# Layer 3 attention: the order of steps on each engine from a table, and each store issued ahead of the previous load

### What does this kernel compute?

```python
B, N, D, NH, MAXLEN = (2, 256, 128, 16, 256)   # the x that it is run on here has shape (4, 1024, 128)
HD = D // NH

def srel_skew(x):
    b, h, n, _ = x.shape
    v = jnp.pad(x, ((0, 0), (0, 0), (0, 0), (1, 0)))
    return v.reshape(b, h, n + 1, n)[:, :, :n, :]
...
qx = split_head(x @ Wq.T)
kx = split_head(x @ Wk.T)
vx = split_head(x @ Wv.T)
ns = jnp.arange(n) + (MAXLEN - n)
ex = rel_embed[ns].reshape(n, NH, HD).transpose(1, 0, 2)
srel = srel_skew(jnp.einsum('bhnd,hmd->bhnm', qx, ex))
inv_dim = 1.0 / np.sqrt(d / NH)
qk = (jnp.einsum('bhnd,bhmd->bhnm', qx, kx) + srel) * inv_dim
mask = 1000000000.0 * jnp.triu(jnp.ones((n, n), dtype=x.dtype), 1)
atten = jax.nn.softmax(qk - mask, axis=-1)
out = jnp.einsum('bhnm,bhmd->bhnd', atten, vx).transpose(0, 2, 1, 3).reshape(b, n, d)
return out @ Wp.T + bp
```

### What does the change do?

SyncE issues the store of quad q + 1 ahead of the load of quad q. The scratch has four slots in place of three, and rows are made four quads ahead of the scores in place of three; bias tiles, tiles of rows and score buffers keep their number. The loops over units become parts (scores or weights, turned, rows), of which each engine takes the next step by the letters of a table: s for scores or weights, t for one chunk of turned weights, v for rows and values. The first letter of a part only starts it. The operations, their shapes and their waits stay. In the diff the three tables are cut to their first line; they go on to the last unit in the same manner.

```diff
--- before.py
+++ after.py
@@ -2432,9 +2432,9 @@
 
 SETS, QUADS, UNITS = B * NG, B * NG * NI, B * NG * NI * JG
 PAIRS = SETS // 2
-R, NS, NR, AHEAD = 3, 3, 2, 3
+R, RS, NS, NR, AHEAD = 3, 4, 3, 2, 4
 WIDE = T
-BEGUN = 16
+BEGUN = 4
 HUGE = 3.0e38
 
 
@@ -2548,16 +2548,16 @@
     nc, act, (e, a, v, g) = k.nc, k.act, att3_lines(k)
     act.wait_ge(e, "rows", quad)
     if quad >= NR:
-        act.wait_ge(k.queue(f"rel_out{(quad - NR) % R}"), quad - NR)
+        act.wait_ge(k.queue(f"rel_out{(quad - NR) % RS}"), quad - NR)
     nc.scalar.copy(s.rows[quad % NR][:], k.ps[:, 6:8].rearrange("p b (j z) -> p (b j) z", j=2)).then_inc(*a.mark("rows", quad))
 
 
 def rel_out_sp(k, s, quad):
-    sp, r, (e, a, v, g) = k.nc.sync, quad % R, att3_lines(k)
+    sp, r, (e, a, v, g) = k.nc.sync, quad % RS, att3_lines(k)
     out = k.queue(f"rel_out{r}")
     k.sp.wait_ge(a, "rows", quad)
-    if quad >= R:
-        k.sp.wait_ge(k.queue(f"rel_back{r}"), quad - R)
+    if quad >= RS:
+        k.sp.wait_ge(k.queue(f"rel_back{(quad - RS) % R}"), quad - RS)
     rows = s.scratch[r].rearrange("j p z -> p j z")
     sp.dma_start(rows[:, :, 0:REL], s.rows[quad % NR][:]).then_inc(*out.mark())
     sp.dma_start(rows[:, :, REL:QW], s.rows[quad % NR][:, :, 0:P]).then_inc(*out.mark(quad))
@@ -2569,10 +2569,10 @@
     if quad >= R:
         k.sp.wait_ge(v, "biased", quad - R)
         k.sp.wait_ge(g, "biased", quad - R)
-    k.sp.wait_ge(k.queue(f"rel_out{r}"), quad)
+    k.sp.wait_ge(k.queue(f"rel_out{quad % RS}"), quad)
     if i >= 3:
-        sp.dma_start(s.bias[r][:, :, 4 * P:5 * P], shifted(s, r, P)).then_inc(*back.mark())
-    sp.dma_start(s.bias[r][:, :, 6 * P:], shifted(s, r, REL)).then_inc(*back.mark(quad))
+        sp.dma_start(s.bias[r][:, :, 4 * P:5 * P], shifted(s, quad % RS, P)).then_inc(*back.mark())
+    sp.dma_start(s.bias[r][:, :, 6 * P:], shifted(s, quad % RS, REL)).then_inc(*back.mark(quad))
 
 
 def rel_pool(k, s, quad):
@@ -2631,6 +2631,7 @@
 def turn_pe(k, s, u):
     nc, pe, ps, (e, a, v, g) = k.nc, k.pe, k.ps, att3_lines(k)
     for lo, hi in chunks3(u):
+        yield
         c = CHUNK_BANKS[u, lo]
         pe.wait_ge(a, "weights", u)
         if c >= 2:
@@ -2686,100 +2689,204 @@
     yield
     pe.wait_ge(a, "out", quad)
     nc.tensor.transpose(ps[:, 7, P:2 * P], s.out_T[:], k.ident[:]).then_inc(*e.mark("out", quad))
-    yield
-
-
-SPAN = 2 * JG * NI
-
-
-def attention_pe(k, s, keep):
-    nc, (e, a, v, g) = k.nc, att3_lines(k)
-    made = k.line("made3_act")
-    values_made_pe(k, s, keep, 0, None)
-    rel_pe(k, s, 0, (made, "v", 0))
-    for quad in range(1, AHEAD):
-        rel_pe(k, s, quad, (a, "rows", quad - 1))
-    free6, free7, valued = (a, "rows", AHEAD - 1), (a, "rows", AHEAD - 1), None
-    for u in range(UNITS + 7):
-        if u % SPAN == BEGUN and u // SPAN + 1 < PAIRS:
-            values_made_pe(k, s, keep, u // SPAN + 1, free6)
-            free6 = (made, "v", u // SPAN + 1)
-        if u % JG == 2 and u // JG + AHEAD < QUADS:
-            rel_pe(k, s, u // JG + AHEAD, free6, free7)
-            free6 = free7 = (a, "rows", u // JG + AHEAD)
-        if 3 <= u < UNITS + 3:
-            turn_pe(k, s, u - 3)
-        if u < UNITS:
-            scores_pe(k, s, u)
-        if u % JG == 3 and u >= 7:
-            valued = values_pe(k, s, u // JG - 1, free7)
-            free7 = (v, "values", u // JG - 1)
-            next(valued)
-        elif u % JG <= 1 and valued:
-            next(valued, None)
-        yield
-
-
-def attention_act(k, s, keep):
+
+
+
+
+
+TURNS4_PE = (
+    "vtsvssssvvvvvsststtstvsststtsvtvvsstsvtstvtvstvttvvtsvvsttsvsttsttvttsvttsvsttsttvttsvttsvsttstvtsttsttvttvssstv"
...
+)
+
+TURNS4_ACT = (
+    "vtsvvvvvssstsvtssstvsvtsvssvtstsvssvtsvtvssvtststvtssvtssttvtssvtsstvtststsvstsvtstssvttsssvtsvstssvtsvstssvtsvt"
...
+)
+
+TURNS4_DVE = (
+    "vtsssststssststvvssststvvssststvvssstvstvtstsstsvtvtstsststvvststststvsvtsttsstsvsvstsstssvvtsstssvvtstvvssstvst"
...
+)
+
+
+LETTERS4 = {"s": "weights", "t": "turned", "v": "rows", "b": "biases", "d": "ways"}
+
+
+def rows_order():
+
+    order = [("made", 0)] + [("rows", quad) for quad in range(AHEAD)]
+    for quad in range(QUADS + 1):
+        if quad % (2 * NI) == BEGUN and quad // (2 * NI) + 1 < PAIRS:
+            order.append(("made", quad // (2 * NI) + 1))
+        if quad + AHEAD < QUADS:
+            order.append(("rows", quad + AHEAD))
+        if quad:
+            order.append(("values", quad - 1))
+    return order
+
+
+def scores_part_pe(k, s):
+    for u in range(UNITS):
+        yield
+        scores_pe(k, s, u)
+
+
+def turned_part_pe(k, s):
+    for u in range(UNITS):
+        yield from turn_pe(k, s, u)
+
+
+def rows_part_pe(k, s, keep):
+    e, a, v, g = att3_lines(k)
+    free6 = free7 = None
+    for what, n in rows_order():
+        yield
+        if what == "made":
+            values_made_pe(k, s, keep, n, free6)
+            free6 = (k.line("made3_act"), "v", n)
+        elif what == "rows":
+            rel_pe(k, s, n, *(x for x in (free6, free7) if x))
+            free6 = free7 = (a, "rows", n)
+        else:
+            yield from values_pe(k, s, n, free7)
+            free7 = (v, "values", n)
+
+
+def weights_part_act(k, s):
+    for u in range(UNITS):
+        yield
+        weights_act(k, s, u)
+
+
+def turned_part_act(k, s):
+    for u in range(UNITS):
+        yield from turn_act(k, s, u)
+
+
+def rows_part_act(k, s):
+    for what, n in rows_order():
+        yield
+        if what == "made":
+            values_made_act(k, s, n)
+        elif what == "rows":
+            rel_act(k, s, n)
+        else:
+            out_act(k, s, n)
+
+
+def weights_part_dve(k, s):
+    for u in range(UNITS):
+        yield
+        weights_dve(k, s, u)
+
+
+def turned_part_dve(k, s):
+    for u in range(UNITS):
+        yield from turn_dve(k, s, u)
+
+
+def rows_part_dve(k, s, keep):
+    for quad in range(QUADS):
+        yield from out_dve(k, s, keep, quad)
+
+
+def out_act(k, s, quad):
     nc, act, (e, a, v, g) = k.nc, k.act, att3_lines(k)
-    values_made_act(k, s, 0)
-    for quad in range(AHEAD):
-        rel_act(k, s, quad)
-    for u in range(UNITS + 7):
-        if u % SPAN == BEGUN and u // SPAN + 1 < PAIRS:
-            values_made_act(k, s, u // SPAN + 1)
-        if u % JG == 0 and u >= 8:
-            quad = u // JG - 2
-            act.wait_ge(e, "values", quad)
-            if quad:
-                act.wait_ge(e, "out", quad - 1)
-            nc.scalar.copy(s.out_T[:], k.ps[:, 7, 0:P]).then_inc(*a.mark("out", quad))
-        if 1 <= u <= UNITS:
-            weights_act(k, s, u - 1)
-        if u % JG == 2 and u // JG + AHEAD < QUADS:
-            rel_act(k, s, u // JG + AHEAD)
-        if 3 <= u < UNITS + 3:
-            turn_act(k, s, u - 3)
-        yield
-
-
-def attention_dve(k, s, keep):
+    act.wait_ge(e, "values", quad)
+    if quad:
+        act.wait_ge(e, "out", quad - 1)
+    nc.scalar.copy(s.out_T[:], k.ps[:, 7, 0:P]).then_inc(*a.mark("out", quad))
+
+
+def out_dve(k, s, keep, quad):
     nc, dve, (e, a, v, g) = k.nc, k.dve, att3_lines(k)
-    for u in range(UNITS + 7):
-        if u % JG == 1 and u >= 9:
-            quad = u // JG - 2
-            (n, i), got = divmod(quad, NI), k.ps[:, 7, P:2 * P].rearrange("p (j n) -> p j n", j=JG)
-            dve.wait_ge(e, "out", quad)
-            nc.vector.reciprocal(s.inv[:], got[:, :, HD]).then_inc(*v.mark())
-            dve.wait_ge(v)
-            to = keep.att[:, n // NG * NI + i, n % NG * JG * HD:(n % NG + 1) * JG * HD]
-            nc.vector.tensor_tensor(to.rearrange("p (j d) -> p j d", j=JG), got[:, :, 0:HD], rep(s.inv[:], 2, HD), ALU.mult).then_inc(
-                *v.mark("values", quad))
-        if 1 <= u <= UNITS:
-            weights_dve(k, s, u - 1)
-        if 3 <= u < UNITS + 3:
-            turn_dve(k, s, u - 3)
-        yield
+    (n, i), got = divmod(quad, NI), k.ps[:, 7, P:2 * P].rearrange("p (j n) -> p j n", j=JG)
+    yield
+    dve.wait_ge(e, "out", quad)
+    nc.vector.reciprocal(s.inv[:], got[:, :, HD]).then_inc(*v.mark())
+    yield
+    dve.wait_ge(v)
+    to = keep.att[:, n // NG * NI + i, n % NG * JG * HD:(n % NG + 1) * JG * HD]
+    nc.vector.tensor_tensor(to.rearrange("p (j d) -> p j d", j=JG), got[:, :, 0:HD], rep(s.inv[:], 2, HD), ALU.mult).then_inc(
+        *v.mark("values", quad))
 
 
 def attention_pool(k, s, keep):
     for quad in range(QUADS):
+        yield
         rel_pool(k, s, quad)
-        yield
 
 
 def attention_sp(k, s, keep):
+
     stacking = None
+    yield
+    rel_out_sp(k, s, 0)
     for quad in range(QUADS):
         m, step = divmod(quad, 2 * NI)
         if step == 4 and m + 1 < PAIRS:
             stacking = stack_sp(k, s, keep, m + 1)
-        rel_out_sp(k, s, quad)
+        if quad + 1 < QUADS:
+            yield
+            rel_out_sp(k, s, quad + 1)
         if stacking:
             for _ in range(3):
+                yield
                 next(stacking, None)
+        yield
 ```

(124 more changed lines are left out.)

### What does the profiler show before the change?

How to read it: one execution, slowest core, us unless ns; L and a number is a source line. 1 busy time by engine, 2 the same in 40 slices (tenths; PEclk the granted TensorE clock), 3 DMA queues, 4 the chain that set the end, 5 groups by cost and what they waited for, 6 DMA issues and landing times.

```text
span 3409.5 us, 39747 instructions
## 1 busy us (share of the span) xinstructions
PE 2455.0 (72%) x13729; PEld 1328.0 (39%) x13729; DVE 2557.3 (75%) x5554; ACT 1631.6 (48%) x3182; POOL 520.9 (15%) x530
## 2 busy tenths in 40 slices
PE   3697967868678686796823079964777777877778
PEld 1333333333334333343302023323555555555554
DVE  3496999989999999898894757862656666666663
ACT  1345345353453533534323146653666666666652
POOL 0000303003021030210302000031222121221210
PEclk9698978979779787796765579976999999999999
DMA  2001101101101010110100041026777677777741
GB/s 69 2 24 36 38 30 27 32 22 33 35 26 34 22 31 26 30 34 19 37 11 26 23 118 38 1 87 169 214 207 214 202 216 207 201 210 219 205 146 50
DMA packets 312995, 286.88 MB, mean 84 GB/s; under 512 B 16504, under 2 KB 286474, under 8 KB 311226
## 3 DMA queue, kind: packets, MB, share of 16 engines
q1 hardware_dynamic: 312794, 284.34, 29.1%
HBM read 151.45 MB, written 124.45 MB: 81 GB/s over the span
## 4 chain that ended last, share of the span: by engine, by line
DVE 40%; PE 28%; ACT 14%; issue 13%; POOL 2%; DMA 2%; SPq 1%; DVEq 0%; POOLq 0%; ACTq 0%
DVE t L2617 4%; PE banks L2640 3%; PE banks L2684 3%; ACT t L2552 2%; DVE t L1017 2%; PE banks L2601 2%; DVE t L1169 2%; DVE t L952 2%; ACT L144 1%; POOL t L2584 1%; ACT t L1395 1%; DVE t L807 1%; DVE t L808 1%; DVE t L1704 1%; DVE t L1700 1%
## 5 line engine op out<-in xcount | busy, mean ns | idle before, releaser
L2640 PE MATMUL banks<-ident,t 128*128 128x128 f32 x2304 | 391.0, 290 | 132.5 <-ACT xT L2655 47.8
L2617 DVE CUSTOM_DVE_ANT_0 t<-banks,t 128x896 f32<-128x896 f32 (+7 forms) x512 | 381.4, 752 | 138.2 <-PE banks L2603 76.3
L2628 ACT ACTIVATE t<-t 128x896 f32<-128x896 f32 (+7 forms) x512 | 398.5, 779 | 175.6 <-DVE t L2617 175.1
L2640 PEld LDWEIGHTS banks<-ident,t 128*128 128x128 f32 x2304 | 259.9, 144 | 239.0 <-ACT xT L2655 63.8
L2584 POOL TENSOR_TENSOR t<-t 128x512 f32<-128x512 f32 x96 | 122.3, 1274 | 779.0 <-DMA t<-relative_scratch 697.3
L2601 PE MATMUL banks<-t 128*128 128x512 bf16 (+3 forms) x768 | 216.2, 337 | 10.2 <-DVE t L2617 10.1
L548 POOL TENSOR_TENSOR t<-t 128x512 f32<-128x512 f32 x28 | 48.1, 1718 | 914.0 <-ACT t L520 914.0
L1085 PE MATMUL banks<-t 128*128 128x512 f32 x256 | 143.3, 643 | 42.4 <-DVE t L1165 32.6
L1740 ACT ACTIVATE t<-t 128x16 f32<-128x16 f32 x256 | 82.5, 322 | 183.9 <-DVE t L1704 142.3
L1119 ACT ACTIVATE t<-banks 128x512 f32<-128x512 f32 x128 | 76.5, 597 | 191.3 <-PE banks L1085 191.1
L2669 DVE COPY xT<-banks 128x512 f32<-128x512 f32 (+1 forms) x192 | 123.7, 644 | 42.6 <-PE banks L2640 42.6
(11 more groups left out here) (452 smaller groups left out, 6076.4 us busy)
## 6 DMA issues: line engine op xcount, KB each, us to landing
relative_scratch<-t SPq DMA_DIRECT2D x128, 512.0 KB, 5.2
t<-relative_scratch SPq DMA_DIRECT2D x128, 512.0 KB, 4.4
relative_scratch<-t SPq DMA_DIRECT2D x128, 256.0 KB, 5.5
t<-in_wmoe SPq DMA_DIRECT2D x64, 384.0 KB, 3.0
t<-relative_scratch SPq DMA_DIRECT2D x80, 256.0 KB, 3.0
t<-cut_scratch SPq DMA_DIRECT2D x192, 64.0 KB
t<-t SPq DMA_DIRECT2D x16, 512.0 KB, 4.2
cut_scratch<-t SPq DMA_DIRECT2D x8, 768.0 KB, 3.5
```

The costliest lines, as they stand in the source:

```text
L2617: nc.vector.tensor_tensor_reduce(s.s[z][:, 0:n], ps[:, b0:b0 + 1 + i // 4, :].rearrange("p b n -> p (b n)")[:, 0:n], s.bias[r][:, j, WIDE ...
L2628: nc.scalar.activation(s.s[z][:, 0:n], s.s[z][:, 0:n], ACT.Exp, scale=-1.0, bias=s.least[:, z:z + 1]).then_inc(*a.mark("weights", u))
L2640: nc.tensor.transpose(ps[:, 4 + c % 2, (t - lo) * P:(t - lo + 1) * P], s.s[u % NS][:, t * P:(t + 1) * P], k.ident[:]).then_inc(*e.mark("tu ...
```

### What were the times without the change?

| | us |
|---|---|
| median of 3 runs | 3405.09 (3401.25 to 3412.91) |
| the profiled execution's own time | 3411.51 |
| its span | 3409.5 |
| TensorE matmul busy | 2455.0 (72%) |
| VectorE busy | 2557.3 (75%) |
| ScalarE busy | 1631.6 (48%) |
| mean granted TensorE clock | 0.851 |

### What was predicted before the run?

No engine was full; TensorE's waits for ScalarE's copies and the queue's waits for its stores mattered. TensorE at 0.85 busy gives 57 us a set, 4 us less, 65 to 70 us over 16 sets: 3335 us, range 3285 to 3385.

### What happened to the run time?

Faster: a run takes 2.9% less time than it did.

The changed kernel took 3306.76 us (median of 4 runs, 3298.66 to 3309.78) beside 3403.17 us of the kernel before in the same comparison: a ratio of 0.9705, 95% interval 0.9684 to 0.9726, some 96 to 100 us less (by the medians and by the ratio). The profiled execution's span went from 3409.5 to 3296.8 us; that execution was the fastest of the four.

A forecast was written before the change was run, and what follows sets the result against it.

The forecast's parts named there:

- both waits matter: Layer 3's attention: TensorE waits for ScalarE's copies of turned weights; the transfer queue stands 502 us for its stores, 119 times.
- narrow units outrun the loads: In layer 3's attention, with the queue standing 4.2 us per store, GpSimd stands for bias loads up to 20.2 us.
- The store ahead of the load: In SyncE's queue the next quad's store goes before the load; 502 us of standing for stores, 4.2 us each, was named.
- The sum: Layer 3's attention, 16 sets: TensorE from 0.79 to 0.85 busy gives 57 us a set, 65 to 70 us less in all.
- the 48.5 us of TensorE: TensorE's need per set of 32 units in layer 3's attention, of some 61 us; the other 12 us are waits.
- an order laid out by unit size: The three compute engines' order follows unit width, 128 to 1024 columns, in place of one fixed lag of three units.
- chains of waits between the engines would remain: In layer 3's attention, buffers of scores (three), turned banks (two) and bias (three) stay, so such chains remain; no size given.
- The other forecast: At TensorE 0.90 busy the gain would be 110 us, but DMA engines would be over 0.8 busy with landings stretched.
- The strongest way to the other side: An engine in order stands at a late step while another is ready: one extra us a set, more contention, 3425 us; slower 0.09.
- GpSimd's wait for the loads: In layer 3's attention GpSimd stands for bias loads up to 20.2 us; most of its wait is idle time costing nothing.

### Why was the prediction right: two limits of nearly equal pace, removed together?

The main cause, outright: the kernel before had two limits at nearly the same pace. SyncE's queue stored a quad's rows, stood until they had landed, and only then issued the load and the next store; the engines' loops held TensorE at ScalarE's late copies of turned weights. From VectorE's first to its last addition a quad took 7.5 us with the queue's limit alone, 7.4 us with the engines' alone, 6.7 us with neither, and 7.6 us with both. With the store put ahead alone the kernel took 3391.16 us (ratio 0.9957), with the new order on the engines alone 3391.47 us (0.9956), with both 3306.76 us (0.9705). Each alone is worth 15 us, both 100; some 70 us come only when both are gone. Both halves included the fourth slot of scratch and the rows made four quads ahead, whose own worth no run shows.

- That both waits matter was right, and so was naming them: TensorE's for ScalarE's copies of turned weights, and the queue's for its own stores, 502 us in a stretch of 900. What the prediction did not say is that each hid the other. It put one busy share of TensorE on the whole change and said nothing of either half; the runs give almost no gain to either alone. The trace of before showed the queue's limit hardly at all on the engines: VectorE stood 10.5 us of 900 for GpSimd's part of the bias, and in its list of waits no engine but SyncE stands for a store to land.
- How the queue holds the engines was put too simply. The prediction had narrow units outrun the loads. The place was right: with the queue in its old order and the engines in the new, 69.3 us of VectorE's idle time ahead of its additions stood at the units of 512 and 640 columns, right behind the narrow blocks. The way was not: the rows' copy on ScalarE stood 99.4 us of 780 for a store to land and free one of the two tiles of rows, and TensorE stood 94.3 us for that copy: the store's landing reached TensorE through a buffer, not through the bias.
- The store ahead of the load was to take the queue's wait away, and it did: from 502.4 us of 900 to 33.6 of 780. The Trainium skill, "DMA: Bandwidth & Descriptors", section "Two DMAs through the same engine are not ordered", says that a transfer which reads what an earlier one writes must wait for the earlier one's semaphore; in this kernel that wait stayed, and the change only puts another quad's store in front of it. No run here tried the load without the wait.
- The sum took the 48.5 us of TensorE that a set was said to need as fixed and let its busy share go from 0.79 to 0.85, which gave 57 us a set and 65 to 70 us in all. No row of before gave the 0.85, so that it came true was luck: the share was 0.86 from VectorE's first to its last addition (735.2 of 858.6 us). The term that was mis-sized is the 48.5 us. It measured 47.6 us a set before and 45.9 after, and 44.8 with one pattern for every size, where the share rose to only 0.82 and the attention was still 90 us shorter than before. The 2304 matmuls that turn the weights covered 391.0 us before and 357.0 after, though one took 290 ns and then 286: by the profile, whose ends of matmuls are modelled, they overlap more when they stand closer. So busy time was not fixed work. The 45.9 us are a little low: 80 of the 384 matmuls of scores of 512 columns are missing from that trace, by the estimate in the result some 14 us or 0.9 us a set, which would make the share 0.87; the other two traces miss none of them. The measured gain, 96 to 100 us, lies inside the range that was given (20 to 120 us), above its middle.
- The prediction spoke of an order laid out by unit size. Size is the small part. With the tables replaced by one pattern per quad, the same for every size, and the store ahead, the kernel took 3318.12 us (0.9743), 88 of the 100 us; with only ScalarE's copies moved ahead of its exponentials in the old loops, and the store ahead, 3350.05 us (0.9832). So about half or more is the store and one shorter lag on ScalarE, and most of the rest comes with the other places in the pattern, those of rows, values and outputs among them. In the run of the old loops TensorE still stood 77.9 us of 780 at the values for the copy of rows, and with the pattern that wait is gone; which of the places counts most was not taken apart.
- That chains of waits between the engines would remain was right: after the change VectorE waits 52.8 us of 780 for GpSimd's part of the bias, beside 9.3 before. The other forecast, that for a gain as large as 110 us the DMA engines would be over 0.8 busy and landings stretched, came half true: they are 0.85 to 0.87 busy, and the loads of 512 KB land in 5.4 us where they took 4.4, but the stores of 512 KB land in 4.3 us where they took 5.2. The same shift came with the store put ahead alone, at a DMA share of 0.76 to 0.80 (loads 4.8 us, stores 3.3), and not with the engines' new order alone (4.4 and 5.2), so it goes with the order of the queue and not only with how busy the DMA engines are.
- The strongest way to the other side was an engine in order that stands at a step whose input is late. It happened in the run of the engines' new order with the queue's old one: TensorE stood 94.3 us of 780 at the values, up to 5.1 us at once, nearly as much as its waits for copies of turned weights had shrunk (from 117 us to 15).

GpSimd's wait for the loads shows how the largest number can mislead: 628.8 us of 900 before and 538.4 us of 780 after, 0.70 and 0.69 of the stretch, while the kernel became 3% faster. Most of that wait is the idle time of an engine that is not the limit.

### What carries over to other kernels?

When two chains wait for each other through shared buffers, look at the queue's own waits as well as the engines': here, with the engines in the new order, a queue that stood once per round for its own store (479.5 us of 780), and hardly ever for its input (some 20 us), was the limit, even though the DMA engines were only 0.74 to 0.77 busy. In the kernel before it stood 502.4 us of 900 for stores and 90 for its input; after the change 33.6 us of 780 for stores and 236 for its input. Removing one of two limits of equal pace measures almost nothing, so a change that gives 0.4% alone should be tried with its partner before it is dropped. And before laying out a schedule by hand for every size, try one pattern with the shorter lag: here it gave 88 of 100 us.

### What was not expected of the hardware?

With the engines' new order and the queue's old one, TensorE's granted clock averaged 0.88 to 0.92 over stretches of 200 us, beside 0.94 to 0.97 with both parts of the change. In that run two stretches of 20 us averaged 0.66, between the two levels of 1.2 and 2.4 GHz, and TensorE had stood 3.65 us and 3.12 us in them for ScalarE's copy of rows; the 40 us from 2620 to 2660, where the longest wait for that copy was 0.4 us (and one of 2.2 us was for another copy), were granted 1.00; the row of their second half stands between the two:

```profile
2600.00:2620.00 20.00, 15.61 (x148) 12.33 (x153) 8.02 (x21) 10.65 (x18) 5.89 (x5) 0.66 0.86 210
2640.00:2660.00 20.00, 17.46 (x212) 13.31 (x206) 13.89 (x53) 15.30 (x33) 2.91 (x3) 1.00 0.76 222
2660.00:2680.00 20.00, 13.57 (x111) 9.62 (x113) 8.74 (x21) 10.54 (x18) 7.10 (x6) 0.66 0.69 199
```

The waits and the lower clock stand together in these rows; over the whole run a matmul that turns weights took 292 ns in the mean, and 286 in the changed kernel. No run here separates what the clock cost from what the waits cost, but a bound can be read: TensorE was busy 767.0 us of the attention in that run and 735.2 in the changed kernel (80 matmuls of scores are missing from both traces), so by this estimate slower or less overlapped matmuls account for at most some 32 of the 100 us by which its attention is longer.
